# The four sums of h on GpSimd instead of VectorE in the first chunk of a fused attention and FFN kernel

### What is the reference?

```python
B, T, D, DS, H = 8, 4096, 1024, 64, 3072
# layer 1: x + x + (decayed linear attention of x) @ Wo, then layernorm
x = _layernorm(x + _L0_attn_ref(x, Wq, bq, Wk, bk, Wv, bv, decay, Wo, bo))
# layer 2: gated FFN with int weights times 1/127, residual, layernorm
gate = jnp.einsum('bsd,hd->bsh', x, wg)
up = jnp.einsum('bsd,hd->bsh', x, wu)
h = jax.nn.silu(gate) * up
x = _layernorm(x + jnp.einsum('bsh,dh->bsd', h, wd))
```

### What does the change do?

`h_sums` is new in GpSimd's program: for each block of the first chunk it does the four additions and subtractions that VectorE's `gu` did at k = 13, counted on a new semaphore `g_s`. It stands ahead of `reload` and of the low parts of products 6 and 5. `sum_done` picks the semaphore: `g_s` for the first 12 blocks, `v_s` for the later ones. VectorE now returns after h of the fourth product in the first chunk, and waits for the fourth sum of the block before ahead of its write to `H21`.

```diff
@@ -176,6 +176,7 @@
         v_y, v_xc, v_lo, v_c, v_h, v_s, v_dn, v_mv2, v_ap2, v_own = [sem("v_" + n) for n in (
             "y", "xc", "lo", "c", "h", "s", "dn", "mv2", "ap2", "own")]
 
+        g_s = sem("g_s")
         g_xl, g_xc, g_lo, g_ve, g_rs1, g_rs2, g_un = [
             sem("g_" + n) for n in ("xl", "xc", "lo", "ve", "rs1", "rs2", "un")]
         block = es.enter_context(nc.Block())
@@ -258,6 +259,13 @@
         def lo_done(e, b, p):
 
             e.wait_ge(g_lo, b * 7 + hidx[p])
+
+        def sum_done(e, b, i):
+
+            if b < NB0:
+                e.wait_ge(g_s, b * 4 + i)
+            else:
+                e.wait_ge(v_s, (b - NB0) * 4 + i)
 
         def xhi_done(e, n, hf, p):
 
@@ -671,7 +679,7 @@
                     b = blocks(n - 1, 1)[-1][0]
                     if i == 0:
                         lo_done(e, b, 2)
-                        e.wait_ge(v_s, b * 4 + 4)
+                        sum_done(e, b, 4)
                     else:
                         lo_done(e, b, 3)
                 for hh in range(2):
@@ -708,7 +716,7 @@
                 elif k == 9:
                     if b >= 1:
                         lo_done(e, b - 1, 4)
-                        e.wait_ge(v_s, (b - 1) * 4 + 1)
+                        sum_done(e, b - 1, 1)
                     e.copy(WS(R2U, w), PB[1][:, 0:w]).then_inc(a_cp, 1)
                 else:
                     if b >= 2:
@@ -719,7 +727,7 @@
                 if p in (1, 4, 2):
                     e.wait_ge(v_h, b * 4 + {1: 1, 4: 2, 2: 3}[p])
                 else:
-                    e.wait_ge(v_s, b * 4 + {5: 1, 6: 2, 7: 3, 3: 4}[p])
+                    sum_done(e, b, {5: 1, 6: 2, 7: 3, 3: 4}[p])
                 e.copy(HT(hH, p, J, u), HSRC(b, p, width(u))).then_inc(a_hi, 1)
 
             def gu(b, J, u, k):
@@ -1043,6 +1051,7 @@
                     if b >= 1:
                         e.wait_ge(a_hi, (b - 1) * 7 + 3)
                         lo_done(e, b - 1, 2)
+                        sum_done(e, b - 1, 4)
                     if chunk_begun(b) is not None:
                         xlo_done(e, chunk_begun(b), 1, 7)
                     e.scalar_tensor_tensor(WS(H21, w), PB[1][:, 0:w], float(QSC * HSC), WS(S21G, w),
@@ -1058,24 +1067,25 @@
                     e.scalar_tensor_tensor(R1U(b, w), R1U(b, w), float(QSC * HSC), R1G(b, w),
                                            ALU.mult, ALU.mult).then_inc(v_h, 1)
 
-                    if b >= 1:
-                        e.wait_ge(a_hi, (b - 1) * 7 + 5)
-                        lo_done(e, b - 1, 5)
+                    if b < NB0:
+                        return
+                    e.wait_ge(a_hi, (b - 1) * 7 + 5)
+                    lo_done(e, b - 1, 5)
                     if chunk_begun(b) is not None:
                         xlo_done(e, chunk_begun(b), 1, 4)
                     e.wait_ge(v_h, b * 4 + 4)
                     e.tensor_tensor(WS(HS1, w), R1U(b, w), WS(R2U, w), ALU.add).then_inc(v_s, 1)
-                    e.wait_ge(v_s, b * 4 + 1)
+                    e.wait_ge(v_s, (b - NB0) * 4 + 1)
                     e.tensor_tensor(WS(HS2, w), WS(HS1, w), E1U(b, w), ALU.subtract).then_inc(v_s, 1)
                     e.tensor_tensor(R1U(b, w), E1U(b, w), R1U(b, w), ALU.subtract).then_inc(v_s, 1)
                     e.wait_ge(a_hi, b * 7 + 1)
                     lo_done(e, b, 1)
-                    e.wait_ge(v_s, b * 4 + 3)
+                    e.wait_ge(v_s, (b - NB0) * 4 + 3)
                     e.tensor_tensor(E1U(b, w), WS(H21, w), WS(HS2, w), ALU.subtract).then_inc(v_s, 1)
 
             def lo(b, J, u, p):
                 e.wait_ge(a_hi, b * 7 + hidx[p])
-                e.wait_ge(v_s, b * 4 + {5: 1, 6: 2, 7: 3, 3: 4}[p])
+                sum_done(e, b, {5: 1, 6: 2, 7: 3, 3: 4}[p])
                 e.tensor_tensor(HT(hL, p, J, u), HSRC(b, p, width(u)), HT(hH, p, J, u),
                                 ALU.subtract).then_inc(v_lo, 1)
 
@@ -1360,6 +1370,24 @@
                 e.tensor_tensor(HT(hL, p, J, u), HSRC(b, p, width(u)), HT(hH, p, J, u),
                                 ALU.subtract).then_inc(g_lo, 1)
 
+            def h_sums(b):
+
+                w = 256
+                e.wait_ge(v_h, b * 4 + 4)
+                if b >= 1:
+                    e.wait_ge(a_hi, (b - 1) * 7 + 5)
+                    lo_done(e, b - 1, 5)
+                else:
+                    xlo_done(e, 0, 1, 4)
+                e.tensor_tensor(WS(HS1, w), R1U(b, w), WS(R2U, w), ALU.add).then_inc(g_s, 1)
+                e.wait_ge(g_s, b * 4 + 1)
+                e.tensor_tensor(WS(HS2, w), WS(HS1, w), E1U(b, w), ALU.subtract).then_inc(g_s, 1)
+                e.tensor_tensor(R1U(b, w), E1U(b, w), R1U(b, w), ALU.subtract).then_inc(g_s, 1)
+                e.wait_ge(a_hi, b * 7 + 1)
+                lo_done(e, b, 1)
+                e.wait_ge(g_s, b * 4 + 3)
+                e.tensor_tensor(E1U(b, w), WS(H21, w), WS(HS2, w), ALU.subtract).then_inc(g_s, 1)
+
             e.memset(epst[:, :], EPS)
             e.memset(nhalf[:, :], -0.5).then_inc(g_ve, 1)
             ve[0] += 1
@@ -1405,6 +1433,8 @@
                             if k == 12:
                                 lo(b, J, u, 2)
                             if k == 13:
+                                if c == 0:
+                                    h_sums(b)
                                 if c == 0 and j < 5:
                                     reload(ph * 8 + j)
                                 lo(b, J, u, 6)
```

### Where does the old version spend its time?

The page is one execution under the profiler, slowest core; times in us unless marked ns, Lnnn a source line. Parts: engine busy times, 40 slices in busy tenths (PEclk is TensorE's granted clock), DMA queues, the critical chain, the costliest instruction groups (busy, mean ns, idle before and its releaser), DMA issues.

```text
span 1977.0 us, 41905 instructions; the slowest of 8 cores (1970.9 to 1977.0 us)
## 1 busy us (share of the span) xinstructions
PE 1930.4 (98%) x14923; PEld 1446.2 (73%) x14923; DVE 1065.5 (54%) x1782; ACT 634.4 (32%) x1206; POOL 707.7 (36%) x688
## 2 busy tenths in 40 slices
PE   7899899999999999999999999999999999999998
PEld 4785666958779586886859768596786958778684
DVE  6777886545454464543545445554445545455244
ACT  4441333313433133331333213332233313333132
POOL 4441344512444034440354303543134512344031
PEclk9999999999999999999999999999999999999999
DMA  8699985734448344473536635375353744547433
GB/s 201 161 234 215 212 218 184 254 134 170 135 131 276 111 171 144 147 254 109 180 113 205 213 121 173 116 233 189 113 176 124 228 167 126 167 125 218 126 126 123
DMA packets 114193, 337.36 MB, mean 171 GB/s; under 512 B 10211, under 2 KB 42468, under 8 KB 113990
## 3 DMA queue, kind: packets, MB, share of 16 engines
q1 hardware_dynamic: 92038, 269.52, 42.4%
q0 software_dynamic: 13888, 50.47, 10.8%
q10 hardware_dynamic: 8064, 14.68, 2.5%
HBM read 303.70 MB, written 49.81 MB: 179 GB/s over the span
## 4 chain that ended last, share of the span: by engine, by line
PE 90%; DVE 3%; DMA 3%; issue 2%; ACT 1%; POOL 1%; SPq 0%; DVEq 0%; ACTq 0%; POOLq 0%
PE pb L471 56%; PE pb L517 28%; PE pb L419 1%; PE pb L329 1%; PE pb L330 1%; PE pb L331 1%; DMA wreg<-wdn_s 1%; DMA wreg<-wguT 1%; DMA xt<-x 1%; PE pb L403 1%; PE pb L402 1%; DMA ws<-xT 0%; DVE xt L1097 0%; PE pb L347 0%; DVE ws L1058 0%
## 5 line engine op out<-in xcount | busy, mean ns | idle before, releaser
L471 PE MATMUL pb<-x1H,wreg 128*128 128x256 f16 x5376 | 1183.3, 273 | 17.1 <-ACT ws L707 7.9
L471 PE MATMUL pb<-x1L,wreg 128*128 128x256 bf16 x5376 | 1183.3, 273 | 0.0
L1360 POOL TENSOR_TENSOR hL<-ws,hH 128x512 bf16<-128x512 f32 (+1 forms) x375 | 423.7, 1148 | 935.5 <-ACT hH L723 935.5
L471 PEld LDWEIGHTS pb<-x1H,wreg 128*128 128x128 f16 x5376 | 526.5, 98 | 89.0 <-issue 22.8
L471 PEld LDWEIGHTS pb<-x1L,wreg 128*128 128x128 f16 x5376 | 526.5, 98 | 64.9
L517 PE MATMUL pb<-wreg,hH 128*128 128x512 f16 x1344 | 510.5, 380 | 7.2 <-DVE xt L1097 5.3
L517 PE MATMUL pb<-wreg,hL 128*128 128x512 f16 x1344 | 510.4, 380 | 0.0
L1097 DVE SCALAR_TENSOR_TENSOR xt<-pb,xt 128x512 f32<-128x512 f32 x252 | 172.5, 690 | 288.0 <-PE pb L517 287.1
L723 ACT CAST hH<-ws 128x512 f16<-128x512 f32 (+1 forms) x375 | 203.0, 575 | 269.2 <-DVE ws L1069 182.9
L517 PEld LDWEIGHTS pb<-wreg,hH 128*128 128x128 f16 x1344 | 131.6, 98 | 167.6 <-issue 17.5
L517 PEld LDWEIGHTS pb<-wreg,hL 128*128 128x128 bf16 x1344 | 131.7, 98 | 150.8 <-issue 1.1
(11 more groups left out here) (183 smaller groups left out, 1439.5 us busy)
## 6 DMA issues: line engine op xcount, KB each, us to landing
wreg<-wgu_s SPq DMA_DIRECT2D x294, 512.0 KB, 3.9
wreg<-wdn_s SPq DMA_DIRECT2D x98, 768.0 KB, 4.3
xt<-x POOLq DMA_DIRECT2D x32, 512.0 KB, 9.1
wgu_s<-wreg SPq DMA_DIRECT2D x24, 640.0 KB, 8.5
xs<-xT ACTq DMA_DIRECT2D x56, 256.0 KB, 5.2
out<-xt POOLq DMA_DIRECT2D x28, 512.0 KB, 6.6
wreg<-wguT POOLq DMA_DIRECT2D x24, 512.0 KB, 11.8
wdn_s<-wreg SPq DMA_DIRECT2D x12, 640.0 KB, 6.1
```

The costliest lines, as they stand in the source:

```text
L471: ins = e.matmul(bank[:, uu * 256:(uu + 1) * 256], wreg[:, wb[uu] + ku * 128:wb[uu] + ku * 128 + 128], xsrc[:, off:off + 256], start=(OPEN ...
L1360: e.tensor_tensor(HT(hL, p, J, u), HSRC(b, p, width(u)), HT(hH, p, J, u), ALU.subtract).then_inc(g_lo, 1)
```

### How long did it take before?

| what | value |
|---|---|
| time, three runs | 1978.86, 1980.43, 2122.41 us; median 1980.43 us |
| profiled execution | 1978.57 us; span of its slowest core 1977.0 us |
| spans of the 8 cores | 1970.9 to 1977.0 us |
| TensorE (PE) busy | 1930.4 us, 98% |
| VectorE (DVE) busy | 1065.5 us, 54% |
| GpSimd (POOL) busy | 707.7 us, 36% |
| ScalarE (ACT) busy | 634.4 us, 32% |
| chain that ended last | PE 90%, DVE 3%, DMA 3%, issue 2%, ACT 1% |

### What was predicted before the run?

In the first chunk VectorE was the fullest engine behind TensorE, but its next addition waits for ScalarE's copy behind the casts. Blocks plus 10, TensorE's hiding minus 2, rstd plus 2.5, down projections minus 3, given as plus 7: 1987.5 us, range 1979 to 1997.

### Did it help?

Change in run time: +0.73%.

The changed kernel took 1993.61 us (median of 5 runs, lowest 1992.91) where the kernel before took 1980.43 us: 13.2 us more. These medians are of all five runs of each; without those in which the cores of one die ran at a lower clock, as in all comparisons from here on, they are 1993.5 and 1978.9 us, 14.6 us apart. The ratio is 1.0073, with a 95% interval of 1.0053 to 1.0093. The direction of the forecast holds, and so does its mechanism at the turn from one block to the next; 1993.6 us lies in its range. But the change cost about twice the 7 us that it was given, and at the head of the down projections it lost time where it was said to win some.

The account below looks back on a forecast made before the run.

Parts of the forecast that it names:

- its mechanism at the turn from one block to the next: First chunk: GpSimd's later second sum delays ScalarE's casts and next copy, so VectorE idles through its freed time; 0.5 us a block.
- The second sum comes 0.6 us later, and the copy behind the casts with it.: Block turns, first chunk: two sums at 0.27 us more plus a hand-over delay the casts, then the next block's first copy.
- The freed time of VectorE stays unused.: Block turns, first chunk: VectorE, already waiting 0.31 us for the copy, idles through its freed time; plus 0.5 us a block.
- GpSimd's later work falls on VectorE's f16 work, 1 us for a block.: First-chunk blocks: weight loads and low parts, issued about 3 us later, meet VectorE's f16 unit work; about 1 us more each.
- At the head of the two down projections VectorE comes 1.8 us sooner, minus 3 us.: Heads of both down projections: VectorE reaches its first evacuation 1.8 us sooner; minus 3 us in all.
- In the first phase TensorE is full and hides part, minus 2 us: First chunk's first phase: TensorE is full, so part of the added block time is hidden; minus 2 us.
- seven of twelve blocks on the path: First chunk: perhaps seven of twelve blocks have VectorE on the path, at 1.5 us each; plus 10 us.
- The rstd on GpSimd stands behind the sums, plus 2.5 us.: First chunk: the layernorm's 1/standard deviation, for which VectorE waited 2.86 us, comes after GpSimd's sums; plus 2.5 us.
- The forecast's way to the other side: Seven VectorE-bound first-chunk blocks: if the copy comes no later, the freed 1.8 us are usable; 10 us shorter, 1970 us.

### Why was the prediction right, and where its size was off?

The forecast was 7 us more (1987.5, range 1979 to 1997); measured were 13.2 us more by the medians of all runs, 1993.6 us, and 14.6 us more by those that are compared here. The terms of the forecast, as rounded in it (10 - 2 + 2.5 - 3), add up to 7.5 and not 7; that slip does not matter beside the rest.

**Main cause.** GpSimd is busy for some 3 us more at every turn from one block to the next, and what stands behind that comes late. The next block waits for it in two ways: through ScalarE, whose casts wait for the second sum and stand ahead of the next block's copies, and through VectorE, whose operations go slower beside GpSimd's delayed ones. At the end of each phase TensorE itself waits for a low part that GpSimd makes behind the sums. The table splits the first chunk of each kernel's trace into its gate and up blocks and its down projections, both phases together: medians over the eight cores of one execution, in us. The cores lie between 178.5 and 183.0 (blocks) and between 84.2 and 85.9 (down projections) in the kernel before, and between 190.9 and 193.1 and 87.7 and 91.3 in the changed one.

| kernel | blocks | down projections | more than before |
|---|---|---|---|
| before | 180.7 | 85.5 | |
| changed: all four sums on GpSimd | 191.4 | 91.1 | 10.7 and 5.5 |
| only the two sums that the casts wait for first on GpSimd | 189.6 | 86.3 | 8.8 and 0.8 |
| only the other two on GpSimd | 184.1 | 85.5 | 3.4 and 0.0 |
| changed, ScalarE's casts moved behind the next block's copies and silu | 184.1 | 90.0 | 3.3 and 4.4 |
| before, the same casts moved | 182.7 | 84.4 | 1.9 and -1.1 |
| before, four additions a block on GpSimd that nobody waits for | 190.8 | 88.1 | 10.1 and 2.6 |
| before, three small powers a block there instead | 190.9 | 91.2 | 10.1 and 5.7 |

Four additions a block on GpSimd that nobody waits for, with the sums left on VectorE, already cost 12 us (ratio 1.0060, interval 1.0045 to 1.0075). Taking the sums off VectorE, as the change does, brought no net gain over that (ratio 1.0073 in all): VectorE's wait for ScalarE's copy grew from 2.4 to 24.8 us, about what the moved sums had cost.

**"The second sum comes 0.6 us later, and the copy behind the casts with it."** Right, a little more. From the end of h to that of the second sum it was 1.05 us (236.52 to 237.57) and is 1.87 us (226.92 to 228.79): 0.8 us later. With ScalarE's casts moved behind the next block's copies and silu the changed kernel took 1985.1 and 1987.7 us, so 5 to 9 of the 14.6 us are this hand-over, and they came back in the blocks (10.7 us more than before, 3.3 with the move); the same move in the kernel before gained nothing (medians of 1979.3 and 1979.0 us). With only the two sums on GpSimd that the casts wait for first, the loss was some 9 us, part of which may be VectorE's own wait for them; with only the other two, some 4 us.

**"The freed time of VectorE stays unused."** Right as long as the copy comes late, and shown by the wait just given: VectorE has 17.5 us of work in a stretch of 30 us, and TensorE 22.4.

**"GpSimd's later work falls on VectorE's f16 work, 1 us for a block."** Right in kind, and for seven blocks nearly to the microsecond. Over the first chunk, VectorE's f16 unit operations and its operations of 256 columns lasted 21.2 us longer than at their undisturbed pace (0.42 us, 0.34 us more for each further one that the timeline merges) in the kernel before, and 28.4 us in the changed one. But this sum does not tell what a kernel loses: it was 40.6 us with the idle additions, 34.6 with the small powers, which cost 15 us and did not slow VectorE themselves, 31.2 with only the last two sums on GpSimd, which cost 4 us, and 24.6 with only the first two, which cost 9. It counts where it meets the path. That the weight loads are issued later too did no harm that the trace shows: VectorE waited 1.2 us for a load in the first chunk before, and not at all after. The Trainium skill ("SBUF — State Buffer", section "SBUF: two separate sides") states that a VectorE operation in a 2-port mode, or with two inputs in SBUF against a GpSimd operation that reads SBUF, and the GpSimd operation share one pair of ports as an exclusive lock: the one that starts first holds it for its whole length, and the other fully blocks. The traces agree in part: beside a run of five GpSimd operations one of VectorE's, of 0.42 us when undisturbed, took 3.90 us. But beside the small powers VectorE's subtractions, with two inputs in SBUF, kept their 0.42 us, and there the measurement decides.

**"At the head of the two down projections VectorE comes 1.8 us sooner, minus 3 us."** This step failed, and it is as large as the whole miss: instead of 3 us less the down projections took 5.5 us more (91.1 instead of 85.5). The first evacuation does come sooner, right behind h. But the third product there needs the low part of product 6, which GpSimd makes behind the four sums: at the first head it was done 4.0 us after h (152.93 to 156.97) where it had taken 2.4 us (147.82 to 150.2). TensorE waited for it twice, 4.4 us in total, which it had not done before, and after the first of these waits its granted clock was 0.52 for 3.5 us. Moving the casts does not help here: TensorE still waited 4.2 us.

**"In the first phase TensorE is full and hides part, minus 2 us", and seven of twelve blocks on the path.** This step failed too, though its sum came out. The blocks of the first phase took 4.7 us more, those of the second 5.8, so next to nothing was hidden in the first. A TensorE that works 29.6 us from 90 to 120 us, as it did in the kernel before, has 0.4 us of slack in 30, and late copies turned into idle time: in the changed kernel it works 28.0 us there. And not seven turns but all twelve have GpSimd's second sum on the chain. Twelve blocks at about 0.9 us are 10.7 us; the forecast had seven at 1.5, minus 2, plus 2.5 for the rstd, which is 10.5. That these agree is luck: the count was too low, and the price of one too high.

**"The rstd on GpSimd stands behind the sums, plus 2.5 us."** The wait grew as said, from 2.86 to 4.73 us, plus 1.9. That it cost as much is not shown: with only the casts moved in the kernel before, VectorE waited 4.7 us for the rstd too, and that kernel was not slower.

The forecast's way to the other side (the freed 1.8 us of a block are usable because the copy comes no later, 10 us less; seven times 1.8 would be 12.6) had its condition named rightly: the copy comes later. With the casts out of the way some of the relief does count, since the blocks then took 3.3 us more than before, and 10.1 us more with idle additions on GpSimd and the sums still on VectorE. Even so that kernel stayed 6 to 9 us over the 1979 us before, and more than half of it (4.4 us by the table) lies in the down projections, behind the late low parts. How the few microseconds left in the blocks divide between slowed VectorE operations and other late work is open: no run has the one without the other.

### What carries over to other kernels?

Before work goes to a less busy engine, ask what waits for its result first and what stands behind that in program order on a third engine: time that is freed on the busiest engine is worth nothing if its next operation waits for a hand-over through the slow one. Then ask what stands behind the moved work on the slower engine itself: here a low part for which TensorE came to wait 4.4 us. Between VectorE and GpSimd the move has one more price, since VectorE's operations go slower beside GpSimd's. A stand-in that keeps GpSimd busy for about as long, with nobody waiting for it, puts a number on these prices (12 us here), but it is not the same load: the sums that stay on VectorE are slowed beside it. And an engine that is 99% busy has 1% of slack: it hides next to nothing of a delay on its path.

### What did the runs show of the hardware that was not expected?

VectorE can lose far more than one GpSimd operation's time. In the changed kernel, on VectorE and on GpSimd:

```profile
79.23 3.90 DVE L1037 SCALAR_TENSOR_TENSOR ws<-ws 128x256 f32<-128x256 f32 x1 [0.81 <-ACT ws L739]
...
79.18 1.30 POOL L1370 TENSOR_TENSOR hL<-ws,hH 128x256 bf16<-128x256 f32 x2
80.44 0.66 POOL L1370 TENSOR_TENSOR hL<-qkv,hH 128x256 bf16<-128x256 f32 x1
81.07 0.66 POOL L1370 TENSOR_TENSOR hL<-at,hH 128x256 bf16<-128x256 f32 x1
81.69 1.15 POOL L1359 TENSOR_TENSOR xl<-xs,xh 128x512 bf16<-128x512 f32 x1
```

VectorE's operation, 0.42 us when undisturbed, began 0.05 us after GpSimd's run of five and ended at 83.13, 0.29 us after the run's end at 82.84. It was not let in between two of them. Not all meetings go this way: other f16 operations beside GpSimd took 0.89 us, and additions that read PSUM kept their 0.42 us. Beside small powers on GpSimd, 128x4 and over 1 us each, VectorE's operations kept their 0.42 us too: how long GpSimd is busy does not tell whether VectorE is slowed. Nor does it take the change: in the kernel before, an f16 operation of VectorE began at 211.34 us, 0.05 us ahead of five low parts on GpSimd (211.39 to 214.56), and took 3.51 us, to 214.85.
